# A graph-recurrent kernel on one core: turning h ahead of the r and z products instead of behind them

## The diff under test

Nothing is computed differently. On TensorE the turns stand between the aggregation and the r and z products instead of behind these. On ScalarE the copy of the turned h stands behind the copy of the upper half of m (and of x) and ahead of the sigmoids, instead of behind them. On VectorE the statistics stand ahead of n_in (the first part of the update), behind the lower half of m, instead of behind n_in.

```diff
@@ ScalarE
                         x_hi(it + s // ROUNDS, 1 - s // ROUNDS, k)
+                    if q and (r or not (isinstance(it, int) and it == 0)):
+                        evacuate(it * 2 + r - 1, q - 1)
                     act.wait_ge(rz_done, it * S + s + 1)
                     wait(act, n_in_ready, it * S + s)
@@
                     last.then_inc(z_ready, 1)
-                    if q and (r or not (isinstance(it, int) and it == 0)):
-                        evacuate(it * 2 + r - 1, q - 1)
                     act.wait_ge(n_in_ready, it * S + s + 1)
                     nc.scalar.activation(n_bank(s), n_in[:, s % 2], ACT.Tanh).then_inc(n_ready, 1)
@@ VectorE
                         m_halves(it + (s + 1) // S, (s + 1) % S)
-                    update(it, s)
                     if s % ROUNDS and (s > ROUNDS or not (isinstance(it, int) and it == 0)):
                         statistics(it * 2 + s // ROUNDS - 1, s % ROUNDS - 1)
+                    update(it, s)
                     finish(it, s)
@@ TensorE, gates()
                 last.then_inc(rz_done, 1)
-                if q and (r or not (isinstance(it, int) and it == 0)):
-                    turn_chunks(it * 2 + r - 1, q - 1)
                 wait(pe, h_ready, it * S + s - 1)
@@ TensorE, turn()
                         aggregate((s + 1) % S)
+                    r, q = divmod(s, ROUNDS)
+                    if q and (r or not (isinstance(it, int) and it == 0)):
+                        turn_chunks(it * 2 + r - 1, q - 1)
                     gates(it, s, more)
```

## What the kernel has to compute

```python
adj = jnp.einsum('bn,tnm->btm', fusion, masker_param) + masker_bias
adj = jax.nn.relu(adj).reshape(b, t, n, n)
adj = adj / (adj.sum(axis=-1, keepdims=True) + 1e-06)
h = jnp.broadcast_to(x[:, None], (b, t, n, d))
m = jnp.einsum('btnd,de->btne', h, weight[0])
m = jnp.einsum('btnm,btmd->btnd', adj, m)
gates = m @ w_ih.T + b_ih + h @ w_hh.T + b_hh
r, z, ng = jnp.split(gates, 3, axis=-1)
r, z = jax.nn.sigmoid(r), jax.nn.sigmoid(z)
ng = jnp.tanh(r * ng)
h = (1.0 - z) * ng + z * h
# then batch norm over the samples, layer norm, softmax over the nodes, and the weighted sum of h
```

## Where the time went without the edit

| what | value |
|---|---|
| median of 3 runs | 2266.16 us (2264.74 to 2270.3) |
| profiled execution | 2267.87 us, span 2266.1 us |
| granted TensorE clock, mean | 0.984 |
| PE busy | 2196.3 us, 97% |
| DVE busy | 1086.5 us, 48% |
| ACT busy | 961.4 us, 42% |
| 1800 to 1870 us, within the second stage | PE 70.00, PEld 55.42, DVE 60.79, ACT 61.92 us busy, clock 1.00 |

### Its profile

How to read it: one execution, slowest core, us unless ns; L and a number is a source line. 1 busy time by engine, 2 the same in 40 slices (tenths; PEclk the granted TensorE clock), 3 DMA queues, 4 the chain that set the end, 5 groups by cost and what they waited for, 6 DMA issues and landing times. The chain is left out here.

```text
span 2266.1 us, 34747 instructions
## 1 busy us (share of the span) xinstructions
PE 2196.3 (97%) x12302; PEld 1738.1 (77%) x12302; DVE 1086.5 (48%) x2177; ACT 961.4 (42%) x1639; POOL 135.4 (6%) x124
## 2 busy tenths in 40 slices
PE   8999999999999999999999999999999999986888
PEld 6888888888888888888888888777777777772333
DVE  4432233323335233322333133278888888884656
ACT  4322122212224122212222122278888888876551
POOL 0000000000000000000000000011101111004340
PEclk9999999999999999999999999999999999997899
DMA  6411222122224322122220223367676776746440
GB/s 215 154 54 64 94 91 90 29 93 90 90 91 144 107 91 93 43 77 91 95 89 28 93 93 72 103 166 197 187 198 180 194 193 183 200 150 194 119 119 5
DMA packets 341600, 264.00 MB, mean 116 GB/s; under 512 B 169318, under 2 KB 302854, under 8 KB 339846
## 3 DMA queue, kind: packets, MB, share of 16 engines
q1 hardware_dynamic: 323402, 225.63, 34.0%
q10 hardware_dynamic: 18144, 37.69, 5.1%
HBM read 195.59 MB, written 67.70 MB: 116 GB/s over the span
## 5 line engine op out<-in xcount | busy, mean ns | idle before, releaser
L443 PE MATMUL psum<-w_hi,x_lo 128*128 128x500 f32 x2080 | 821.2, 395 | 8.9 <-DVE w_lo L292 8.9
L443 PE MATMUL psum<-w_lo,x_hi 128*128 128x500 f32 (+1 forms) x2080 | 808.4, 389 | 0.0
L443 PE MATMUL psum<-w_hi,x_hi 128*128 128x500 f32 x1920 | 744.2, 388 | 0.0
L355 DVE TENSOR_REDUCE rows<-u 128x10 f32<-128x500 f32 x160 | 107.6, 673 | 889.6 <-ACT u L305 889.1
L443 PEld LDWEIGHTS psum<-w_hi,x_lo 128*128 128x128 f32 x2080 | 391.6, 188 | 83.7 <-issue 8.2
L443 PEld LDWEIGHTS psum<-w_lo,x_hi 128*128 128x128 f32 (+1 forms) x2080 | 391.9, 188 | 72.2
L443 PEld LDWEIGHTS psum<-w_hi,x_hi 128*128 128x128 f32 x1920 | 361.0, 188 | 73.0
L311 ACT COPY at<-psum 125x512 f32<-125x512 f32 x160 | 93.5, 585 | 676.4 <-PE psum L425 676.4
L305 ACT ACTIVATE u<-psum 128x500 f32<-128x500 f32 x160 | 93.8, 586 | 344.3 <-PE psum L443 344.3
L764 PE MATMUL psum<-adj_sb,xs_sb 100*64 100x100 f32 x2048 | 200.6, 350 | 1.6 <-PEq L145 1.6
L744 POOL TENSOR_TENSOR xg_lo<-xg_sb,xg_hi 128x400 fp32r<-128x400 f32 x64 | 67.0, 1050 | 1927.5 <-ACT xg_hi L593 1927.5
(11 more groups left out here) (162 smaller groups left out, 2277.8 us busy)
## 6 DMA issues: line engine op xcount, KB each, us to landing
w_raw<-W SPq DMA_DIRECT2D x140, 500.0 KB, 7.9
adjT<-at SPq DMA_DIRECT2D x160, 250.0 KB
adj_sb<-adjT SPq DMA_DIRECT2D x32, 1250.0 KB
xs_sb<-xz SPq DMA_DIRECT2D x16, 1600.0 KB
hF<-hC ACTq DMA_DIRECT2D x96, 256.0 KB, 6.5
h<-hF SPq DMA_DIRECT2D x64, 256.0 KB, 4.2
xg_sb<-xg ACTq DMA_DIRECT2D x14, 800.0 KB, 8.0
h<-hF SPq DMA_DIRECT2D x48, 192.0 KB, 3.5
```

Of the source, the lines that this page charges most:

```text
L355: nc.vector.tensor_reduce(rows[:, 0], u[:, c2], AX.X, ALU.add).then_inc(dve_step, 1)
L443: last = nc.tensor.matmul(mm_out(w % 2), a[0:r, w, k, :], b[0:r, k, :], start=k == 0 and n == 0, stop=k == KF and n == 1)
```

## Forecast, written ahead of the run

The prediction took TensorE to bound the second stage; 6 x 0.19 + 0.2 = 1.34 us per tile, 20 us over 15 tiles, raised 2266 us to 2286 us, between 2272 and 2301.

## Timing with the edit

New time over old: 1.0082, so slower.

The changed kernel takes 2284.97 us (median of 6 runs, 2283.95 to 2286.5) against 2266.26 us before (6 runs): 18.7 us slower, a ratio of 1.0082 with a 95% interval of 1.0069 to 1.0095. The profiled execution has a span of 2284.4 us, 18.3 us longer than before, at the same mean granted clock of 0.984.

The account below looks back on a forecast made before the run.

Parts of the forecast that it names:

- The step's length: Second stage, TensorE: a step with four turns, from turns to turns, takes 4.66 us, 0.19 us more than 4.47 us.
- the turns' old cost: Four turns between r and z and n: 4.47 us less 4.14 us for a step without turns, so 0.33 us.
- The new cost: Four turns between aggregation and r and z: 0.42 us for loads plus 0.10 us for a gap, 0.52 us.
- the added gap: Pause in TensorE's weight loads from the turns' second change of array shape, estimated at 0.10 us per step.
- The sum: Second stage: six steps at 0.19 us plus about 0.2 us in the seventh, 1.34 us per tile, 20 us over 15.
- VectorE's idle time: Statistics ahead of n_in leave VectorE's tanh wait unfilled, 0.57 us; with about 9 us in 70 spare, little counted.
- ScalarE's earlier copy: Copying the turned h earlier on ScalarE in the second stage gains nothing while TensorE sets the pace.
- The way to the other side: Aggregation to turns costs no gap, so gaps are only exchanged and time stays 2266 us; chance 0.11 within 0.3%.

## Looking back

### Why the prediction was right in its main step, and where it missed

**The main cause.** One more border of shape in TensorE's array in each step with turns makes the kernel 18.7 us slower. The aggregation loads weights of 100 x 64, the turns and the n product 128 x 128, and the r and z products 64 x 128. Where neighbouring blocks differ in this, the weight loads pause for 0.26 to 0.30 us (0.17 us behind four turns); between the turns and the n product they do not. At a border the first load of the new block is not hidden behind products of the block before. Inside r and z, before the change, the last load starts at 1804.56 us and its product at 1804.74, 0.18 us later; at the border behind it the load of the turns and their first product both start at 1805.01. Before, n followed the turns, and the two counted as one block. After, r and z follow the turns and n follows r and z: four borders instead of three. The Trainium skill, "TensorEngine Tiling (Array Packing)", section "Key Properties", states that changing the tiling mode, and not just the tile, drains TensorE. The traces here agree as far as they show it: a pause at each of these borders, and none between turns and n, which share their shape.

**That it is the shape.** With n placed between the turns and r and z, and the turns still directly behind the aggregation, the time was 2270.5 us; with the turns behind n, 2268.6 us. Both have three borders, and in both the load next to the turns on n's side starts without a pause. With the turns in the middle of r and z there are five, and the time was 2305.9 us with a step of 4.87 us. So a step takes 4.46 to 4.50 us with three borders, 4.67 us with four and 4.87 us with five. The type of the products is not what counts: turns (fp32) to n (fp32r) is free, and r and z to n, both fp32r, pauses for 0.27 us. Nor is it a semaphore or a new PSUM bank: n writes another bank than the turns and waits for h, and starts without a pause, while with the turns in the middle of r and z the term behind them waits for no semaphore of its own and still pauses for 0.17 us.

**Which shapes count as different.** Not every difference in size is a border. In the first stage, weights of 97 x 128 and of 128 x 125 stand beside weights of 128 x 128, and no pause is printed:

```profile
1203.34 0.19 PEld L443 LDWEIGHTS psum<-w_lo,x_hi 97*128 97x128 f32 x1
1203.57 0.19 PEld L443 LDWEIGHTS psum<-w_hi,x_lo 128*128 128x128 f32 x1
...
1208.97 0.63 PEld L425 LDWEIGHTS psum<-ident_sb,an 128*125 128x125 f32 x4
1209.52 0.19 PEld L443 LDWEIGHTS psum<-w_hi,x_lo 128*128 128x128 f32 x1
```

The borders with a pause in the second stage all have a block of 64 rows or of 64 columns on one side or on both. So in the aggregation's 100 x 64 it is likely the 64 columns that count, and not the 100 rows; no run here changed one of the two alone.

**The step's length, predicted at 4.66 us for the step with turns, 0.19 more.** Measured: 4.67 us, 0.20 more. The close agreement is partly luck: two terms behind it were each 0.06 to 0.07 us too small, and cancelled. The prediction took the turns' old cost as 4.47 less the 4.14 us of one step without turns, 0.33 us. That step was a slow one: the steps without turns took between 4.07 and 4.14 us before and take 4.08 us after the change, and the distance from the turns to n before was 0.39 us. The new cost was estimated at 0.52 us, of which 0.10 us was the added gap; it is 0.59 us, and the gap behind the turns is 0.17 us.

**The sum, predicted at 1.34 us per tile and 20 us over 15 tiles.** In the 122 steps that were compared, the 89 with four turns grew by 18.2 us (0.20 us each) and the 14 with a single chunk by 2.6 us (0.19 us each), 20.8 us together, or about 1.4 us per tile. The 122 steps grew by 19.1 us. Most of the difference is 1.4 us at the stage's start, where one step took 9.62 us before and 8.24 us after (7.5 to 10.4 us over all the kernels here, so this is no gain of the change); the steps without turns became 0.3 us shorter in all. The steps with four turns did not all grow alike: the first of a tile grew by 0.15 us, as r and z waited there for the lower half of m before, in most tiles 0.05 us beyond the usual pause, and do so no longer; the fifth grew by 0.26 us.

**VectorE's idle time, predicted to cost little.** The times show no cost. VectorE waits 72 us for tanh after the change, and with its order put back only 17.7 us, while the time is 2284.4 us against 2285.0 us, within the spread of the runs.

**ScalarE's earlier copy, predicted to gain nothing while TensorE sets the pace.** This step was wrong. With TensorE's order alone changed the kernel took 2304.7 us; with ScalarE's move added to it, 2284.4 us. The move is worth 20 us. All turns share one PSUM bank, so each batch of turns waits for the copy of the one before. Moving the turns ahead of r and z puts them 1.3 us earlier in the step, and the old copy, behind both sigmoids, then ends only 0.05 us before they start, in most steps. The prediction judged the copy by which engine sets the pace, and not by who waits for what it frees. Since both moves were part of the change, the total was not touched.

**The way to the other side, that aggregation to turns costs no pause.** It does: 0.29 us, as from the aggregation to r and z.

### What to carry to other kernels

Where TensorE is the bound and takes blocks of different array shapes in turn, count the borders in its order, and put blocks of one shape side by side: here each border cost about 0.2 us per step, for a block of one turned chunk as for a block of four. Read what a block costs from start to start of its neighbours in the trace, from several steps, since a single step may hold a wait of its own. When a block of TensorE is moved ahead, look for the buffer that it writes and for the engine that frees it, and move the freeing along.

### What was not expected of the hardware

A single turned chunk was nearly free between r and z and n: its load and n's first one both started at 1818.43 us, and the step took 4.13 us, where steps without turns took 4.07 to 4.14 us. In its new place the step takes 4.32 us, so that a chunk of 0.14 us of loads costs 0.24 us more than no turns at all (4.08 us). The idle time that the profile prints ahead of a load understates the border behind the turns: 0.17 us for four chunks, and none printed for one. In one step of most tiles after the change the loads of r and z take 0.22 us each instead of 0.19 us and the step 4.75 us; that step is back at 4.66 us with VectorE's order put back. Yet the kernel before had such loads too, with the statistics behind n_in: 0.22 us at 1821.29 us, in the step without turns that took 4.14 us. What slows them is open.
